# Two graph layers over a 4096x4096 adjacency: mask making on GpSimd, the order of minima and lifts, and the pairing of the last tiles

## The chip, the cores and the metric

The kernel runs on one core of a Trainium2 chip, in one launch. The metric is device time in microseconds (us), lower is better. The engines are named as in the profile: PE is TensorE (PEld its weight loads), DVE is VectorE, ACT is ScalarE, POOL is GpSimd, SP is SyncE, which here only issues DMAs (SPq is its queue). L701 is line 701 of the kernel before.

## The reference, cut to what matters

```python
# x [4096,128], adj [4096,4096] (dense storage, nonzero on the diagonal and in few other places)
coefs = exp(-evals * t)                      # spectral layer; adj stands for the eigenvectors
x = layernorm(x + adj @ (coefs[:, None] * (adj.T @ x)))
Wh = x @ W                                   # attention layer
e  = leaky_relu((Wh @ a[:128])[:, None] + (Wh @ a[128:])[None, :], 0.2)
e  = where((adj > 0) | eye, e, -9e15)
out = layernorm(x + softmax(e, axis=1) @ Wh)
```

All in fp32. A row whose softmax is taken is called a source (src), the other index a destination (dst).

## The kernel before, in words

**Three stages.** The spectral product `adj.T @ x` reads the whole matrix once (L563). The back stage reads it again in eight groups of 512 rows (`g` 0 to 7) and 32 column tiles of 128 (`k`): PE transposes a tile (L701), ACT copies it to SBUF (L914) and DVE makes the low part of a split in two fp32r parts (L997); three products with the filtered rows follow (L605). In group 7 `whole(g, k)` holds: the tile stays in fp32, DVE does nothing for it, and PE does one fp32 product, which the trace shows as two matmul records (L599). Each group also ends the layernorm of the group before, projects it (L627, L633) and keeps its dst values (`keep_dst`).

**Masks.** From each transposed tile an int8 mask is made that is 1 where there is no edge: even `k` on ACT (L884), odd `k` on POOL in two instructions (`close_mask`: L489 clips into a scratch row, L492 scales to 0 or 1). ACT does not overwrite a tile before POOL has made its mask (`masks_pool`). SP writes the masks to DRAM (L364) as pairs of tiles by chunk of 1024 sources. There are four chunks (`c` 0 to 3) and 16 pairs (`j`).

**Shifts.** The softmax is taken against a shift per source that DVE gets from the nearest unmasked dst. A fold task `(c, j)` loads one pair's int8 mask from DRAM into a place (`load_pens`, L383, "pens") and runs two instructions of 128x1024 (`take_nearest`, L1147 in SBUF or L1154 in PSUM). When all 16 pairs of a chunk are folded, PE transposes the minima (`turn_nearest`, L673), DVE reduces them (`find_least`, L1102), PE spreads them (`spread_least`, L682), and DVE makes the shift (`make_shift`: L1110, L1114, and for chunks above 0 L1130, which keeps shift plus src row for POOL in `base_rows`). `turn_nearest` and `spread_least` stand at written tiles in PE's order, so PE waits there.

**Scores.** For each chunk and tile `t` a score tile of 128x1024 is lifted, by DVE in one instruction (L1096), or by ACT and POOL (ACT `bend`, L896; POOL L515) for the tiles in `POOL_TILES[c]`. Chunks 1 and 2 give POOL the odd tiles, chunk 3 those with `t % 5` 2 or 4, chunk 0 none. POOL then issues the accumulating DMA that adds the masks of a pair (`add_mask`, L522, "add"), ACT takes the exponent (L890), and PE multiplies with the values (`attend`, L732: two fp32 products of 512 columns, four records). A tile of chunk c is overwritten by chunk c+1 once it has been attended.

**Chunk 0** starts inside group 7: 24 tiles are lifted against a first shift from 12 pairs, the last 8 against the true one. DVE then rescales the first sum (L1261) and joins the two sums (`join_sums`, L1216).

**Orders written out by hand.** Fold tasks are in one list `TASKS`: those of groups 2 to 7 (`BACK_TASKS`, at the tiles in `FOLD_STEPS`), `FIRST_TASKS` (chunk 0, pairs 12 to 15), `NEXT_TASKS` (chunk 1, pairs 12 to 15), and those inside chunks 1 and 2 (`LATE_TASKS`, at the tiles in `LATE_STEPS`). `pen_place(n)` says into which place task n is loaded. SP issues its DMAs in program order: a load waits until the task that used the place before is folded, and the reload of layernormed rows (`load_x1`, L430) and the writes of results (`write_rows`, L434) stand between the loads.

## Time and profile before

| what | value |
|---|---|
| median of 3 runs | 826.58 us (825.68 to 826.66) |
| profiled execution, its own time | 830.96 us |
| its span | 829.2 us |
| PE, DVE, ACT, POOL busy | 754.2, 667.0, 604.9, 401.6 us |
| mean DMA rate | 297 GB/s |

The profile is of one execution, and its instants are us from the start of its span. Busy PE is not PE at its peak, since matmuls are pipelined. The stages can be told by the line that PE runs: L563 first, L701 with L605 or L599 from 190.3 us, L732 from 520 us.

### The profile page before, as it was taken

How to read it: one execution, taken by the hardware profiler on the slowest of the kernel's cores; microseconds unless marked ns; L12 is line 12 of the kernel's file. 1: busy time of each engine (PE TensorE's matmuls, PEld its weight loads, DVE VectorE, ACT ScalarE, POOL GpSimd, SP SyncE). 2: the span in 40 equal slices, each digit the busy share in tenths (PEclk: the TensorE clock that was granted, in tenths of full speed). 3: DMA queues.
4: the chain of work that ended last, by engine and by line, in shares of the span. 5: the costliest groups of instructions: out<-in, count | busy, mean ns of one | idle time of the engine just before them, and what ended most of it. 6: DMA issues, size and time to landing. Idle time of an engine off the chain costs nothing.

```text
span 829.2 us, 11105 instructions
## 1 busy us (share of the span) xinstructions
PE 754.2 (91%) x3374; PEld 521.3 (63%) x3374; DVE 667.0 (80%) x904; ACT 604.9 (73%) x900; POOL 401.6 (48%) x421
## 2 busy tenths in 40 slices
PE   4999999999999999999999999997478787689994
PEld 4788888888888888878787755443233432244441
DVE  5999999998765868698999799887779949999702
ACT  5788888877787878777777668785268874777674
POOL 1000000005564656578777779411595756589900
PEclk9999999999999999999999999999779999989997
DMA  8999999996888989889899939995599998899993
GB/s 330 417 414 416 416 416 417 416 410 238 264 300 284 325 259 335 270 309 329 289 352 300 303 100 271 280 255 139 143 288 297 297 302 250 222 267 287 287 285 91
DMA packets 100230, 246.07 MB, mean 297 GB/s; under 512 B 5810, under 2 KB 59220, under 8 KB 83796
## 3 DMA queue, kind: packets, MB, share of 16 engines
q1 hardware_dynamic: 90624, 178.28, 59.9%
q0 software_dynamic: 9216, 67.11, 29.7%
q8 instruction: 23, 0.38, 0.2%
q14 instruction: 27, 0.22, 0.1%
q10 hardware_dynamic: 340, 0.08, 0.0%
HBM read 174.15 MB, written 20.97 MB: 235 GB/s over the span
## 4 chain that ended last, share of the span: by engine, by line
PE 49%; DMA 12%; DVE 11%; POOL 11%; issue 11%; ACT 4%; SPq 1%; DVEq 0%; POOLq 0%; ACTq 0%
PE ps L563 21%; PE ps L605 12%; PE ps L701 7%; PE ps L732 5%; DMA late_rows<-mask_dram 5%; DMA mask_dram<-mask 3%; DMA pens<-mask_dram 3%; DVE nearest L1147 3%; POOL mask L492 3%; POOL turned L489 3%; DVE ps L1154 2%; POOL work L522 2%; POOL work L515 1%; DVE late_rows L1096 1%; DVE adjT_low L997 1%
## 5 line engine op out<-in xcount | busy, mean ns | idle before, releaser
L489 POOL TENSOR_SCALAR turned<-adjT_high 128x512 f32<-128x512 f32 x112 | 83.1, 742 | 267.0 <-ACT adjT_high L914 254.7
L997 DVE TENSOR_TENSOR adjT_low<-ps,adjT_high 128x512 fp32r<-128x512 f32 x224 | 149.1, 683 | 51.5 <-ACT adjT_high L914 50.9
L914 ACT ACTIVATE adjT_high<-ps 128x512 fp32r<-128x512 f32 x224 | 131.4, 597 | 55.0 <-PE ps L701 53.0
L997 DVE TENSOR_TENSOR split_low<-work,split_high 128x1024 fp32r<-128x1024 f32 x128 | 156.1, 1225 | 17.2 <-ACT split_high L800 6.3
L800 ACT ACTIVATE split_high<-work 128x1024 fp32r<-128x1024 f32 x128 | 135.4, 1062 | 34.5 <-PE ps L563 26.8
L701 PE MATMUL ps<-ident,work 128*128 128x128 f32 x1024 | 152.9, 272 | 0.0
L701 PEld LDWEIGHTS ps<-ident,work 128*128 128x128 f32 x1024 | 126.6, 140 | 41.7 <-issue 15.8
L732 PE MATMUL ps<-work,values 128*128 128x512 f32 x256 | 119.5, 615 | 27.7 <-ACT work L890 27.5
L732 PE MATMUL ps<-late_rows,values 128*128 128x512 f32 x256 | 116.4, 611 | 7.6 <-ACT late_rows L890 7.6
L492 POOL TENSOR_SCALAR mask<-turned 128x512 int8<-128x512 f32 x128 | 110.8, 866 | 10.6
L605 PE MATMUL ps<-adjT_high,split_high 128*128 128x512 f32 x224 | 107.1, 478 | 4.5 <-DVE adjT_low L997 4.4
L563 PE MATMUL ps<-split_high,adjT_high 128*128 128x512 f32 x256 | 100.5, 393 | 11.0 <-DVE split_low L997 11.0
L890 ACT ACTIVATE work<-work,bias_dst 128x1024 f32<-128x1024 f32 x64 | 70.7, 1142 | 49.3 <-DMA work<-mask_dram 49.3
L732 PEld LDWEIGHTS ps<-work,values 128*128 128x128 f32 x256 | 48.3, 196 | 90.7 <-issue 51.8
L563 PE MATMUL ps<-split_low,adjT_high 128*128 128x512 f32 x256 | 100.1, 391 | 0.0
L563 PE MATMUL ps<-split_high,adjT_low 128*128 128x512 f32 x256 | 100.1, 391 | 0.0
L890 ACT ACTIVATE late_rows<-late_rows,bias_dst 128x1024 f32<-128x1024 f32 x64 | 70.9, 1138 | 30.8 <-DMA late_rows<-mask_dram 30.8
L732 PEld LDWEIGHTS ps<-late_rows,values 128*128 128x128 f32 x256 | 48.8, 195 | 70.0 <-issue 54.5
L605 PE MATMUL ps<-adjT_low,split_high 128*128 128x512 f32 x224 | 88.3, 394 | 0.0
L605 PE MATMUL ps<-adjT_high,split_low 128*128 128x512 f32 x224 | 87.5, 391 | 0.0
L884 ACT ACTIVATE mask<-adjT_high 128x512 int8<-128x512 f32 x112 | 69.9, 624 | 5.6 <-DMA mask_dram<-mask 5.6
L522 POOL DMA_DIRECT2D late_rows<-mask_dram x32 | 37.7, 1240 | 66.7 <-DVE late_rows L1096 66.7
(116 smaller groups left out, 1187.1 us busy)
## 6 DMA issues: line engine op xcount, KB each, us to landing
work<-in_adj SPq DMA_DIRECT2D x64, 1024.0 KB, 11.8
work<-in_adj SPq DMA_DIRECT2D x32, 2048.0 KB, 9.2
work<-mask_dram POOLq DMA_DIRECT2D x32, 1024.0 KB, 10.3
late_rows<-mask_dram POOLq DMA_DIRECT2D x32, 1024.0 KB, 10.3
mask_dram<-mask SPq DMA_DIRECT2D x64, 256.0 KB, 7.1
pens<-mask_dram SPq DMA_DIRECT2D x27, 256.0 KB, 4.0
turned_pens<-mask_dram SPq DMA_DIRECT2D x27, 256.0 KB, 3.9
nearest_pens<-mask_dram SPq DMA_DIRECT2D x10, 256.0 KB, 6.4
```

The source lines that it names most:

```text
L489: nc.gpsimd.tensor_scalar(clipped, turned_part(g, k), TINY, 0.0, ALU.min, ALU.max)\
L492: nc.gpsimd.tensor_scalar(mask[:, batch % MASKS, first:first + GW], clipped, -1.0 / TINY, 1.0, ALU.mult, ALU.add).then_inc(masks_pool, 1)
L522: pool.dma_start(score_pair(j), mask_dram[j, c, :, :, :].rearrange("p i n -> p (i n)"), accum_op=ALU.add).then_inc(mask_added[j], 16)
L563: mm = nc.tensor.matmul(ps[:, 2 * q + b, :], xs[:, s, :], adjs[:, cols], start=(first and s == 0 and n == 0), stop=(last and s == SLOTS - ...
L605: mm = nc.tensor.matmul(ps[:, 4 + g % 2, :], ys[:, m, :], adjs, start=(m == 0 and n == 0), stop=(m == TILES - 1 and n == 2))
L701: mm = nc.tensor.transpose(ps[:, k % 4, u * P:(u + 1) * P], work[:, s, c:c + P], ident[:, :])
L732: mm = nc.tensor.matmul(ps[:, bank + b, :], values[:, t, :], score_tile(t)[:, b * GW:(b + 1) * GW], start=(t in starts), stop=(t in stops))
L800: nc.scalar.activation(piece_parts(q)[0], work[:, s, q * PIECE:(q + 1) * PIECE], ACT.Copy)\
L884: nc.scalar.activation(mask[:, batch % MASKS, first:first + GW], turned_part(g, k), ACT.Relu, bias=1.0, scale=-1.0 / TINY).then_inc(masks_ ...
L890: nc.scalar.activation(score_tile(t), score_tile(t), ACT.Exp, bias=bias_dst[:, t:t + 1], scale=-SCALE)\
L914: nc.scalar.activation(part[:, k % 4, :], ps[:, k % 4, :], ACT.Copy)\
L997: return nc.vector.tensor_tensor(low, whole, high.bitcast(fp32), ALU.subtract)
```

## The change

POOL makes its mask in one instruction (`is_le` 0) straight from the tile, and no scratch row is left; that row becomes a place for pens. In group 6 every fourth tile is whole. The tasks and their places are laid out anew: chunk 1's last pairs are folded around chunk 0's, before the lifts of tiles 18 to 30, and `NEXT_TASKS` is gone. Tasks inside chunk 1 go from 12 to 13 and inside chunk 2 from 15 to 16, and their places from six to four. PE turns the minima of chunk 0 at tile 8 (was 12) and of chunk 1 at tile 16 (was 27), and spreads them at 10 and 18 (were 13 and 28). POOL lifts tiles 27, 29 and 31 of chunk 0, from a kept shift. PE projects the last group's values before its src row. The last four tiles of chunk 3 are attended for the left 512 sources first and then for the right. Loads of pens in the back stage follow a rule (`pens_wanted`) in place of a table, and in group 7 masks are written ahead of them. `HAND_PAIRS` is empty, so `load_hand` is never called.

```diff
     POOL_TILES = {
-        0: (),
+        0: (27, 29, 31),
...
     BACK_TASKS = {
...
-        6: chunk_tasks(0, (8, 9)) + chunk_tasks(1, (8, 9)) + chunk_tasks(2, (0, 1)) + chunk_tasks(0, (10, 11)),
-        7: chunk_tasks(1, (10, 11)) + chunk_tasks(2, (2, 3, 4)),
+        6: chunk_tasks(0, (8, 9)) + chunk_tasks(1, (8, 9)) + chunk_tasks(2, range(THIRD)) + chunk_tasks(0, (10, 11)),
+        7: chunk_tasks(1, (10, 11)) + chunk_tasks(0, (12, 13)),
     }
-    FIRST_TASKS = chunk_tasks(0, range(12, 16))
-    NEXT_TASKS = chunk_tasks(1, range(12, 16))
-    LATE_TASKS = {1: chunk_tasks(2, range(5, 16)) + chunk_tasks(3, (0,)), 2: chunk_tasks(3, range(1, 16))}
+    FIRST_TASKS = chunk_tasks(1, (12, 13)) + chunk_tasks(0, (14, 15)) + chunk_tasks(1, (14, 15))
+    LATE_TASKS = {1: chunk_tasks(2, range(THIRD, PAIRS)), 2: chunk_tasks(3, range(0, PAIRS))}
...
-        6: tuple(range(0, 24, 2)) + (27, 28, 29, 30),
-        7: (6, 7, 8, 11, 14, 15, 16, 19, 22, 23),
+        6: tuple(range(0, 21, 2)) + (22, 24, 25, 27, 28, 29, 30),
+        7: (6, 7, 8, 11, 27, 28, 29, 30),
     }
+    LATE_STEPS = {1: (7, 8, 9, 10, 11, 12, 13, 15, 16, 18, 20, 22, 24),
+                  2: (0, 1, 3, 4, 6, 7, 9, 10, 12, 13, 15, 16, 18, 19, 21, 22)}
...
     def pen_place(n):
-        if n < IN_BACK - len(BACK_TASKS[GROUPS - 1]):
+        if n < IN_SIXTH:
             return n % 5
-        if n == IN_FIRST - 1:
-            return 7
         if n < IN_FIRST:
-            return (0, 1, 4)[n % 3]
-        if n < IN_NEXT:
-            return (0, 1, 5, 6)[n % 4]
-        return (2, 3, 0, 1, 5, 6)[(n - IN_NEXT) % 6]
+            return (0, 1, 4, 7)[(n - IN_SIXTH) % 4]
+        return (2, 3, 0, 1)[(n - IN_FIRST) % 4]
...
     def whole(g, k):
-        return g == GROUPS - 1
+        return g == GROUPS - 1 or (g == GROUPS - 2 and k % 4 == 0)
...
+            n = load_many_pens(max(IN_BACK + 2 - n, 0))
             sp.wait_ge(x1_ready, GROUPS)
...
+            n = load_many_pens(IN_FIRST - n)
...
+            for c in range(1, CHUNKS):
+                for t in range(TILES):
...
+                    if t in LATE_STEPS.get(c, ()):
+                        n = load_many_pens(1)
+                    if (c, t) == (1, 12):
+                        load_x1(1)
+                    if (c, t) == (1, 26):
+                        write_rows(0)
+                        load_x1(2)
+                    if (c, t) == (2, 2):
+                        write_rows(1)
+                        load_x1(3)
...
             def close_mask(g, k):
...
-                nc.gpsimd.tensor_scalar(clipped, turned_part(g, k), TINY, 0.0, ALU.min, ALU.max)\
-                    .then_inc(clipped_made, 1)
-                pool.wait_ge(clipped_made, (g * TILES + k + 1) // 2)
-                nc.gpsimd.tensor_scalar(mask[:, batch % MASKS, first:first + GW], clipped, -1.0 / TINY, 1.0,
-                                        ALU.mult, ALU.add).then_inc(masks_pool, 1)
+                nc.gpsimd.tensor_scalar(mask[:, batch % MASKS, first:first + GW], turned_part(g, k), 0.0, None,
+                                        ALU.is_le).then_inc(masks_pool, 1)
...
                 for t in range(TILES):
-                    attend(c, t)
+                    if c == JOINED and t >= TILES - LAST_TILES:
+                        attend(c, t, (0,))
+                    else:
+                        attend(c, t)
                     if c == 0:
...
                         if t == 4:
+                            project_values(GROUPS - 1)
+                        if t == 7:
                             project_src(GROUPS - 1)
-                        if t == 5:
-                            project_values(GROUPS - 1)
-                        if t == 12:
-                            pe.wait_ge(values_ready, GROUPS)
-                            pe.wait_ge(dst_ready, GROUPS)
+                        if t == 8:
+                            pe.wait_ge(src_ready, GROUPS)
                             turn_nearest(0, 1)
-                        if t == 13:
+                        if t == 10:
                             spread_least(1)
-                        if t == 27:
+                        if t == 16:
                             pe.wait_ge(shift_made, 2)
                             turn_nearest(1, 2)
-                        if t == 28:
+                        if t == 18:
                             spread_least(2)
...
+            for t in range(TILES - LAST_TILES, TILES):
+                attend(JOINED, t, (1,))
             turn_attended(GROUPS - 2)
...
                         if t == 9:
+                            keep_values(GROUPS - 1)
                             keep_src(GROUPS - 1)
-                            keep_values(GROUPS - 1)
+                        if t == 11:
+                            for early in POOL_TILES[0]:
+                                bend(0, early)
...
-            LIFT_STEPS = (9, 10, 12, 13, 17, 18, 20, 21, 25, 26, 28, 29)
+            LIFT_STEPS = (9, 10, 12, 13, 15, 16, 18, 19, 21, 22, 24, 25)
...
+            lifts(12, 13)
             for _ in finish_back(GROUPS - 1):
                 pass
-            for t in (14, 15):
-                lift(0, t)
-            for _ in range(2):
-                take_both(n)
-                n += 1
-            for t in range(16, 20):
-                lift(0, t)
+            lifts(14, 15)
+            take_both(n)
+            lifts(16, 17)
+            take_both(n + 1)
             keep_dst(GROUPS - 1)
...
+            take_both(n + 2)
+            take_both(n + 3)
+            lifts(18, 19)
+            for b in range(2):
+                find_least(1, b)
+            take_both(n + 4)
+            take_both(n + 5)
+            n += len(FIRST_TASKS)
             dve.wait_ge(sumT_ready, GROUPS)
+            for b in range(MASKS):
+                dve.wait_ge(mask_out[b], GROUPS * SLOTS // MASKS * 32)
             make_shift(0, 1)
-            dve.wait_ge(shift_made, 2)
+            lifts(20, 21)
+            for b in range(2):
+                find_least(2, b)
+            lifts(22, 23)
+            keep_shift(0)
             nc.vector.tensor_tensor(first_shift, first_shift, shift, ALU.subtract).then_inc(shift_change, 1)
-            for t in range(EARLY, 28):
-                lift(0, t)
-            for _ in NEXT_TASKS:
-                take_both(n)
-                n += 1
-            for t in range(28, TILES):
-                lift(0, t)
-                if t in (29, 30):
-                    find_least(2, t - 29)
+            lifts(24, 25, 26, 28, 30)
             make_shift(1, 2)
+            keep_shift(1)
```

## Rows read from the trace of the kernel before

**Rows 1.** The page: the span, and the queue of the accumulating DMAs

```profile
span 829.2 us, 11105 instructions
...
q0 software_dynamic: 9216, 67.11, 29.7%
```

**Rows 2.** PE timeline, attention: start, us, line, records [idle before <-releaser]

```profile
585.32 5.32 PE L732 MATMUL ps<-late_rows,values 128*128 128x512 f32 x12
606.09 12.93 PE L732 MATMUL ps<-work,values 128*128 128x512 f32 x24 [15.46 <-ACT work L890]
...
727.82 1.94 PE L673 MATMUL ps<-ident,nearest 128*128 128x128 f32 x8 [6.17 <-DVE nearest L1151]
...
759.18 10.46 PE L732 MATMUL ps<-work,values 128*128 128x512 f32 x24
...
809.48 7.13 PE L732 MATMUL ps<-late_rows,values 128*128 128x512 f32 x16 [0.20 <-ACT late_rows L890]
```

**Rows 3.** Windows: us; busy of PE, PEld, DVE, ACT, POOL; PE clock; DMA share; GB/s

```profile
590.00:600.00 10.00, 0.63 (x2) 0.00 (x0) 9.70 (x10) 0.00 (x0) 10.00 (x6) 0.69 0.52 151
...
610.00:620.00 10.00, 10.00 (x26) 4.55 (x25) 5.50 (x7) 7.65 (x8) 10.00 (x7) 0.96 1.03 287
```

**Rows 4.** DVE timeline, attention: shifts, the join, ends of folds, waits

```profile
550.27 1.42 DVE L1110 SCALAR_TENSOR_TENSOR base_rows<-ps,slope_src 128x512 f32<-128x512 f32 x2 [1.03 <-PE ps L682]
...
585.52 1.42 DVE L1110 SCALAR_TENSOR_TENSOR base_rows<-ps,slope_src 128x512 f32<-128x512 f32 x2 [6.75 <-PE ps L682]
...
596.15 0.69 DVE L1216 TENSOR_TENSOR turned<-ps,turned 128x512 f32<-128x512 f32 x1
...
619.49 0.18 DVE L1197 RECIPROCAL one_over_sum<-ps 128x4 f32<-128x4 f32 x1 [4.37 <-PE ps L612]
...
658.39 1.23 DVE L1130 TENSOR_TENSOR base_rows<-ps,slope_src 128x1024 f32<-128x1024 f32 x1
...
682.34 2.71 DVE L1154 SCALAR_TENSOR_TENSOR ps<-pens,minus_dst,ps 128x1024 f32<-128x1024 int8 x2 [8.53 <-DMA pens<-mask_dram]
...
726.39 1.28 DVE L1151 SCALAR_TENSOR_TENSOR nearest<-pens,minus_dst,ps 128x1024 f32<-128x1024 int8 x1
```

**Rows 5.** Window of the back stage, group 6, columns as in rows 3

```profile
430.00:470.00 40.00, 38.01 (x224) 30.37 (x223) 38.69 (x59) 29.72 (x59) 29.99 (x31) 1.00 0.91 298
```

**Rows 6.** PE timeline: transposes of neighbouring tiles, split in group 6, whole in 7

```profile
462.14 0.60 PE L701 MATMUL ps<-ident,work 128*128 128x128 f32 x4
...
463.27 0.60 PE L701 MATMUL ps<-ident,work 128*128 128x128 f32 x4
...
506.01 0.60 PE L701 MATMUL ps<-ident,work 128*128 128x128 f32 x4
...
507.30 0.60 PE L701 MATMUL ps<-ident,work 128*128 128x128 f32 x4
```

**Rows 7.** Groups by line: line engine op xcount | busy, mean ns | idle before

```profile
L997 DVE TENSOR_TENSOR adjT_low<-ps,adjT_high 128x512 fp32r<-128x512 f32 x224 | 149.1, 683 | 51.5 <-ACT adjT_high L914 50.9
...
L492 POOL TENSOR_SCALAR mask<-turned 128x512 int8<-128x512 f32 x128 | 110.8, 866 | 10.6
...
L515 POOL TENSOR_TENSOR work<-base_rows,work 128x1024 f32<-128x1024 f32 x22 | 62.4, 2945 | 14.1 <-DVE base_rows L1130 14.1
...
L489 POOL TENSOR_SCALAR turned<-adjT_high 128x512 f32<-128x512 f32 x112 | 83.1, 742 | 267.0 <-ACT adjT_high L914 254.7 <-DMA mask_dram<-mask 9.3 <-POOL mask L492 3.0
...
L1096 DVE SCALAR_TENSOR_TENSOR work<-slope_src,slope_dst,ps 128x1024 f32<-128x1024 f32 x26 | 32.2, 1274 | 0.0
```

**Rows 8.** POOL timeline: L492 alone, L489 beside DVE, chunk 0's last add

```profile
346.89 0.62 POOL L492 TENSOR_SCALAR mask<-turned 128x512 int8<-128x512 f32 x1
...
502.20 1.39 POOL L489 TENSOR_SCALAR turned<-adjT_whole 128x512 f32<-128x512 f32 x1 [0.15 <-POOL mask L492]
...
579.06 0.86 POOL L522 DMA_DIRECT2D late_rows<-mask_dram  x1 [5.36 <-DVE late_rows L1096]
```

**Rows 9.** DMA issues, window 600:650: count, KB each, median us to landing

```profile
pens<-mask_dram SPq DMA_DIRECT2D x3, 256.0 KB, 24.1
```

More of the change, by code:

```diff
@@ L405, in _ @@
                     sp.wait_ge(adjT_psum, g * TILES + (s + 1) * KP)
-                    if (g, s) == (GROUPS - 1, SLOTS - 1):
+                    if g == GROUPS - 1:
                         write_mask(g, s)
-                    for _ in range(PENS_LOADED.get(g, (0,) * SLOTS)[s]):
+                    while n < pens_wanted(n, g, s):
                         load_pens(n)
@@ L730, in attend @@
                     pe.wait_ge(values_ready, t // G + 1)
-                for b in range(2):
+                for b in sides:
                     mm = nc.tensor.matmul(ps[:, bank + b, :], values[:, t, :],
```

159 lines of the change are left out of this document (87 added, 72 removed).

## The prediction, made before the changed kernel was run

> **What bounds the kernel now.** The stages have different limits, so the shares of busy time do not answer this. I read the page first, then PE's timeline through the attention stage, since PE has the last long work, and then DVE's and POOL's at each place where PE stood idle.
>
> The span is 829.2 us [rows 1]. The profiled execution took 830.96 us, 4.4 us above the median of 826.58 us. The sum is made against 830.96 and then set against the median.
>
> PE's timeline shows where the time can be had. Chunk 0's last attends end at 590.6 (585.32 + 5.32), and chunk 1's begin at 606.09 after 15.5 us idle [rows 2]. From chunk 3's transposed minima at 727.82, which PE had waited 6.2 us for, there is hardly a gap: attends of chunk 3 from 759.18, of its last four tiles from 809.48 [rows 2]. So from the last fold of chunk 3 (726.39 + 1.28 = 727.7 [rows 4]) to the end it takes 829.2 - 727.7 = 101.5 us, nearly all of it PE. What moves that fold moves the end. An add takes 829.2 x 29.7% / 64 = 3.85 us of all 16 DMA engines [rows 1], and an attended pair takes PE some 7.13 / 2 = 3.6 us [rows 2], so in chunk 3 DMA is close behind PE.
>
> The fold is set by DVE, back to chunk 0. DMA is at 0.52 of its capacity in 590 to 600, where nothing is ready to be added, against 1.03 at 610 [rows 3]. DVE made chunk 1's shift at 585.52 after 6.75 us of waiting for PE's spread, joined the sums by 596.8 (596.15 + 0.69), waited 4.37 us at 619.49 for rows that PE turned late, kept chunk 2's shift by 659.6 (658.39 + 1.23) and stood 8.53 us before 682.34 for a load of pens [rows 4]. The rest of 597 to 727 is lifts and folds in written order.
>
> **The change, part by part.**
>
> *POOL's mask.* Two instructions become one, 128 times. Alone L492 takes 0.62 us; beside DVE's work L489 takes 1.39 [rows 8]; the means are 866 and 742 ns [rows 7]. No row shows `is_le`. It writes int8 as L492 does and is one pass, so I take L492's 0.62 alone and 0.87 on the mean; the bounds are 0.62 and 0.866 + 0.742 = 1.61, what the two took together. That saves POOL 0.74 us for every two tiles, and nearly twice that beside DVE. In groups 0 to 6 that is off the path and costed at nothing: PE, or DVE in the full groups, covers it; without that cover it would still be a gain. In group 7 the early adds go out some 3 us sooner, but DVE's lifts gate the adds after them.
>
> *Group 6.* PE was busy 38.01 of 40 us and DVE 38.69 [rows 5], so DVE holds PE up there by about 2 us. The change takes eight low parts of 683 ns from DVE [rows 7], 5.5 us, and gives it one task more, 2.7 us. PE's pitch is 1.13 us for a split tile and 1.29 for a whole one [rows 6], which adds 8 x 0.16 = 1.3 us. Net of the two, and with one task less in group 7: **-1 us**, bounds 0 and -4.
>
> *Chunk 0 on DVE.* A task's two folds take 2.71 us [rows 4], a lift 1.27 [rows 7]. Ahead of chunk 0's shift there stand six tasks instead of four, counted from group 7's end (+5.4), and four lifts less (-5.1), so that shift stays near 550. After it DVE has the shift's own 2.8 us, nine lifts (11.4), the minima, a kept shift and the difference (about 1.3 each, like the 1.23 at 658.39 [rows 4]), then about 3 us of waiting for PE to reach tile 16: chunk 1's shift comes near 571 instead of 585.5.
>
> *What is late next.* Not all of these 14 us are won. POOL's three lifts of chunk 0 wait for the kept shift (about 561) and take 2.95 us each [rows 7], and each holds the add behind it. The last add then goes out near 572.5 instead of 579.1 [rows 8]. Before, attends ended 11.5 us after it; behind four adds in a row I allow 2 us more, so 586 instead of 590.6. DVE meets two waits early in chunk 1: `scale_first_sum`, for an ACT copy behind the exponent of tile 28, and `join_sums`, for all of chunk 0's attends. Eight of chunk 1's lifts and all its folds are queued behind these, and POOL's adds behind the lifts. The join would end near 588 instead of 596.8. Of these 9 us I take back 2: loads for (1, 14) and (1, 15) stand in SP's order behind the last mask writes and the write of `x1_dram`. **-7 us**, bounds -3 and -11.
>
> *Chunk 1.* It folds 13 tasks instead of 12: **+2.7** (chunk 2's shift is then kept near 659.6 - 1 - 7 + 2.7 - 4.4 = 650). The wait of 4.37 us at 619.49 [rows 4] was for tile 5's transposes; adds of chunk 1 start with its shift, some 14 us sooner, while DVE is only 7 us early, so PE is ahead: **-4.4**, bounds -4.4 and 0.
>
> *Chunk 2.* 16 tasks instead of 15: **+2.7**. Before the wait that ended at 682.34 [rows 4], SP had issued the first results, the reload of rows and pens together. The order stays nearly the same, and the places go from six to four. In the full stretch a load of pens landed after 24.1 us [rows 9] with up to six in flight, 4 us each, which four places can feed too. In its favour: chunk 1's first seven tasks now nearly follow one another, so its adds come about one per 6.7 us, and DMA has room when results and rows are moved. I take **-5** of the 8.53, bounds -8.5 and +2.
>
> The trace has the loads of pens waiting beside adds while DMA was full. The Trainium skill ("DMA: Bandwidth & Descriptors", Queues, rings and completion order) says that each DMA engine round-robins between queues by packets. By that rule a load of pens pays for an add's packets for as long as adds are queued, whatever its own size, and fewer places would not help it; the third rival below is that case.
>
> *The tail.* The last four tiles are attended half by half. The right halves, 4 x 7.13 / 16 x 2 = 3.6 us [rows 2], all come after the last left half, where one whole tile, 1.8 us, stood before; the left sum's copy on ACT, about 1 us with its hand-over, hides beside them: **+0.7**, bounds -1 and +1.7.
>
> *At nothing.* The bends and the projection's order on ACT (ACT had waits in chunk 0), and the rule for loads in groups 1 to 6, as they come a slot early or at the same one. Their cover gone, an idle PE slot of 1 us or so appears for each.
>
> Sum: -1 - 7 + 2.7 - 4.4 + 2.7 - 5 + 0.7 = **-11.3 us**. The profiled execution would be 830.96 - 11.3 = 819.7, the median 826.58 - 11.3 = **815.3 us**.
>
> **The rivals.**
>
> *All of the earlier shift is kept.* The join is 11 us early, group 6 gives 4, the pens' wait goes altogether: -4 - 11 + 2.7 - 4.4 + 2.7 - 8.5 + 0.7 = -21.8, so 804.8. For it: DMA was half idle before 600. Against: the join hangs on the last add. Chance 0.15.
>
> *The gain is eaten in chunk 0.* Pens for the six tasks come late behind mask and row writes, or PE's waits at tiles 8 and 16 hold chunk 0; the join is 3 us early and chunk 2's wait stays: -1 - 3 + 2.7 - 4.4 + 2.7 + 0.7 = -2.3, so 824.3. Chance 0.17, of which 0.05 is within 0.2% of before.
>
> *The loads of pens become the bound (slower).* Its place is chunk 2. With four loads in flight and 24.1 us to landing [rows 9], a task comes every 6 us. DVE's own pace is (727.7 - 682.3) / 12 = 3.8 us for a task with its lifts [rows 4]. Twelve of the 16 tasks at 6 us and four at 3.8 make 87 us from a kept shift at 650, so the last fold comes at 737, against 727.7; with the tail's 0.7 that is +10, so 836.6. It decides once tasks come slower than (727.7 - 650) / 16 = 4.9 us each. For it: the 8.53 us of waiting, with two places more. Against: the queue was full then, and chunk 1's adds now come slower. Chance 0.1.
>
> *It does not do what it says.* `is_le` on POOL could run as slow as the pair, 1.61 us; then the kernel keeps the gains of the attention stage: -11.3 + 1 = -10.3, inside the forecast.
>
> **How the numbers follow.** The forecast's case has 0.58. The range starts at the first rival, 805, and ends at 827, about no change, which takes in the second rival and most of the terms' high bounds together (0 - 3 + 2.7 - 4.4 + 2.7 + 0 + 1.7 = -0.3), and leaves the third out. About 0.2% is what a measurement of this kernel can tell from no change, 1.7 us. Faster: 0.58 + 0.15 + 0.12 = 0.85, from which I take 0.03 for waits that I did not see. Same 0.06, slower 0.12.
>
> **What would show it.** Right: POOL's line for masks once per odd tile at 0.6 to 0.9 us; chunk 1's transposed minima on PE before 560 and its shift on DVE near 571; the join near 588 to 590; no wait near the reciprocal of chunk 1; chunk 2's shift kept near 650; chunk 3's last fold near 716; 101 to 103 us from there to the end. Wrong: DVE standing for pens for more than 8 us in chunk 2, a join after 594, or a DMA share below 0.8 through chunks 1 and 2 with DVE full, which would say that DVE's order and not DMA sets the pace.

## The result and the profile after

The changed kernel took **822.46 us** (median of 19 runs, 817.68 to 827.56). The kernel before, run beside it, took 834.58 us (19 runs, 825.68 to 838.46). The ratio is 0.9889 with a 95% interval of 0.9859 to 0.9919: faster by 9.3 us, or 1.1%. The three runs shown at first had a median of 826.58, and against that it is only 4.1 us. Executions of both kernels spread by more than 1% in one series, so from here on only ratios to runs on the same chip count. The profiled execution took 824.67 us with a span of 822.9, 6.3 less than the 829.2 of [rows 1].

The page after, with the rows that answer to [rows 1, 7]:

```profile
span 822.9 us, 10866 instructions
...
q0 software_dynamic: 9216, 67.11, 30.1%
...
L518 POOL TENSOR_SCALAR mask<-adjT_high 128x512 int8<-128x512 f32 x112 | 179.8, 1607 | 270.7 <-ACT adjT_high L954 250.1
```

The one comparison costs POOL 1607 ns on the mean, against 866 + 742 = 1608 for the two instructions that it replaces. Nothing was saved there on the mean.

DVE's timeline after (start, us, engine, line, operation; idle before it and the releaser in brackets), for [rows 4]:

```profile
535.25 2.70 DVE L1193 SCALAR_TENSOR_TENSOR nearest<-turned_pens,minus_dst,nearest 128x1024 f32<-128x1024 int8 x2 [2.98 <-DMA turned_pens<-mask_dram]
...
539.59 1.28 DVE L1193 SCALAR_TENSOR_TENSOR nearest<-turned_pens,minus_dst,nearest 128x1024 f32<-128x1024 int8 x1 [1.63 <-DMA turned_pens<-mask_dram]
...
562.05 1.29 DVE L1147 TENSOR_REDUCE least<-ps 128x4 f32<-128x512 f32 x2 [5.33 <-PE ps L705]
...
565.64 1.22 DVE L1176 TENSOR_TENSOR base_rows<-ps,slope_src 128x1024 f32<-128x1024 f32 x1
...
586.36 4.83 DVE L1307 TENSOR_TENSOR turned<-turned 128x1024 f32<-128x1024 f32 x1 [6.12 <-ACT turned L998]
591.12 2.46 DVE L1141 SCALAR_TENSOR_TENSOR work<-slope_src,slope_dst,ps 128x1024 f32<-128x1024 f32 x2
...
594.22 0.69 DVE L1262 TENSOR_TENSOR turned<-ps,turned 128x512 f32<-128x512 f32 x1
595.87 1.29 DVE L1195 TENSOR_SCALAR ps<-turned_pens,minus_dst 128x1024 f32<-128x1024 int8 x1 [0.97 <-DMA turned_pens<-mask_dram]
...
646.08 1.22 DVE L1204 TENSOR_TENSOR nearest<-ps,nearest 128x1024 f32<-128x1024 f32 x1
...
657.82 1.42 DVE L1155 SCALAR_TENSOR_TENSOR base_rows<-ps,slope_src 128x512 f32<-128x512 f32 x2 [4.73 <-PE ps L714]
...
660.61 1.23 DVE L1176 TENSOR_TENSOR base_rows<-ps,slope_src 128x1024 f32<-128x1024 f32 x1
...
722.03 1.28 DVE L1197 SCALAR_TENSOR_TENSOR nearest<-turned_pens,minus_dst,ps 128x1024 f32<-128x1024 int8 x1
```

L1147 is `find_least`, L1176 `keep_shift`, L1307 `scale_first_sum`, L1262 the join, L1204 and L1197 the last folds of chunks 2 and 3. The reader sees two waits for pens in chunk 0, one for PE's transposed minima, the shift kept at 566.9 (565.64 + 1.22), a scaling that takes 4.83 us, the join done at 594.9, 0.97 us of waiting for pens behind it, and no wait for pens in chunk 2. In the kernel before, chunk 2's last fold and the task of chunk 3 that stood behind it were:

```profile
644.46 1.22 DVE L1158 TENSOR_TENSOR nearest<-ps,nearest 128x1024 f32<-128x1024 f32 x1
...
647.20 1.28 DVE L1149 TENSOR_SCALAR ps<-nearest_pens,minus_dst 128x1024 f32<-128x1024 int8 x1
```

PE's timeline after, for [rows 2] (L705 transposes minima, L714 spreads them, L764 attends):

```profile
582.12 11.07 PE L764 MATMUL ps<-late_rows,values 128*128 128x512 f32 x24 [0.36 <-ACT late_rows L926]
593.03 7.06 PE L764 MATMUL ps<-work,values 128*128 128x512 f32 x16
...
647.45 1.94 PE L705 MATMUL ps<-ident,nearest 128*128 128x128 f32 x8 [13.32 <-DVE nearest L1204]
649.18 6.82 PE L764 MATMUL ps<-late_rows,values 128*128 128x512 f32 x12
655.84 1.95 PE L714 MATMUL ps<-ident,least 128*128 128x128 f32 x16
...
725.18 6.37 PE L764 MATMUL ps<-late_rows,values 128*128 128x512 f32 x12
```

The same two places in the kernel before, the minima of chunk 2 and the three tiles attended behind those of chunk 3:

```profile
645.83 1.06 PE L673 MATMUL ps<-ident,nearest 128*128 128x128 f32 x8 [2.72 <-DVE nearest L1158]
...
729.55 7.41 PE L732 MATMUL ps<-late_rows,values 128*128 128x512 f32 x12
```

The hole of 15.5 us ahead of chunk 1 is closed. At tile 16 of chunk 1, where PE waits for DVE's last fold of chunk 2, it stood 2.7 us before and stands 13.3 us now.

Windows after (start:end, us, then busy time of PE, PEld, DVE, ACT, POOL, granted clock, DMA share, GB/s); the first answers to [rows 5]:

```profile
430.00:470.00 40.00, 39.96 (x233) 30.82 (x231) 36.99 (x55) 30.32 (x59) 30.80 (x17) 1.00 0.92 315
640.00:647.00 7.00, 0.00 (x0) 0.00 (x0) 6.70 (x12) 2.19 (x2) 5.42 (x4) 0.50 1.04 300
647.00:657.00 10.00, 9.55 (x31) 5.79 (x32) 5.16 (x6) 4.39 (x10) 5.87 (x5) 0.74 0.94 255
```

In group 6 PE is now full and DVE has 3 us to spare. After PE's 13.3 us of idling the granted clock is at 0.50, the 1.2 GHz level, and three attended tiles take 6.82 us; chunk 0's six in the row at 582.12 take 11.07, so three take about 5.5.

Five stretches account for the span, each from these rows and those of [rows 1, 4]. The prediction has one sum from the join to chunk 2's kept shift, so one forecast stands for the second and third row:

| Stretch | before | after | difference | forecast |
|---|---|---|---|---|
| start to the join | 596.8 | 594.9 | -1.9 | -8 |
| join to chunk 2's last fold | 48.9 | 52.4 | +3.5 | -1.7 |
| from there to chunk 2's kept shift | 13.9 | 14.5 | +0.6 | in the row above |
| from there to chunk 3's last fold | 68.1 | 61.5 | -6.6 | -2.3 |
| from there to the end | 101.5 | 99.6 | -1.9 | +0.7 |
| sum | 829.2 | 822.9 | -6.3 | -11.3 |

### The profile page after: what moved, and what is told of

It reads as the page before. It is cut to its first block and busy times, and to the rows that moved or that the text cites. A ratio compares the mean times of both kernels' runs of the same rounds, so it can differ in the third digit from the quotient of the medians.

```text
span 822.9 us, 10866 instructions
## 1 busy us (share of the span) xinstructions
PE 752.6 (91%) x3366; PEld 520.8 (63%) x3366; DVE 655.3 (80%) x894; ACT 607.7 (74%) x903; POOL 409.4 (50%) x296
## 5 line engine op out<-in xcount | busy, mean ns | idle before, releaser
L518 POOL TENSOR_SCALAR mask<-adjT_high 128x512 int8<-128x512 f32 x112 | 179.8, 1607 | 270.7 <-ACT adjT_high L954 250.1
L1042 DVE TENSOR_TENSOR adjT_low<-ps,adjT_high 128x512 fp32r<-128x512 f32 x216 | 143.8, 684 | 57.9 <-ACT adjT_high L954 57.3
L954 ACT ACTIVATE adjT_high<-ps 128x512 fp32r<-128x512 f32 x216 | 126.2, 598 | 48.4 <-PE ps L733 44.4
L764 PE MATMUL ps<-work,values 128*128 128x512 f32 x256 | 116.6, 607 | 9.5 <-ACT work L926 9.5
L764 PE MATMUL ps<-late_rows,values 128*128 128x512 f32 x256 | 115.9, 607 | 5.1 <-ACT late_rows L926 5.1
L630 PE MATMUL ps<-adjT_high,split_high 128*128 128x512 f32 x216 | 103.2, 478 | 2.9 <-DVE adjT_low L1042 2.6
L764 PEld LDWEIGHTS ps<-work,values 128*128 128x128 f32 x256 | 48.2, 194 | 69.7 <-issue 51.8
L764 PEld LDWEIGHTS ps<-late_rows,values 128*128 128x128 f32 x256 | 48.7, 195 | 68.0 <-issue 53.4
L630 PE MATMUL ps<-adjT_low,split_high 128*128 128x512 f32 x216 | 85.2, 394 | 0.0
L630 PE MATMUL ps<-adjT_high,split_low 128*128 128x512 f32 x216 | 84.4, 391 | 0.0
L920 ACT ACTIVATE mask<-adjT_high 128x512 int8<-128x512 f32 x104 | 65.2, 627 | 12.6 <-DMA mask_dram<-mask 12.6
L541 POOL TENSOR_TENSOR late_rows<-base_rows,late_rows 128x1024 f32<-128x1024 f32 x25 | 70.8, 2910 | 0.1
L541 POOL TENSOR_TENSOR work<-base_rows,work 128x1024 f32<-128x1024 f32 x22 | 61.1, 2841 | 10.9 <-DVE base_rows L1176 10.9
## 6 DMA issues: line engine op xcount, KB each, us to landing
work<-in_adj SPq DMA_DIRECT2D x64, 1024.0 KB, 11.6
```

The source lines that it names most:

```text
L518: nc.gpsimd.tensor_scalar(mask[:, batch % MASKS, first:first + GW], turned_part(g, k), 0.0, None, ALU.is_le).then_inc(masks_pool, 1)
L541: nc.gpsimd.tensor_tensor(halves(score_tile(t)), base_rows[:, c % 2, :, :], halves(score_tile(t)), ALU.subtract).then_inc(lifted_pool, 1)
L630: mm = nc.tensor.matmul(ps[:, 4 + g % 2, :], ys[:, m, :], adjs, start=(m == 0 and n == 0), stop=(m == TILES - 1 and n == 2))
L764: mm = nc.tensor.matmul(ps[:, bank + b, :], values[:, t, :], score_tile(t)[:, b * GW:(b + 1) * GW], start=(t in starts), stop=(t in stops))
L920: nc.scalar.activation(mask[:, batch % MASKS, first:first + GW], turned_part(g, k), ACT.Relu, bias=1.0, scale=-1.0 / TINY).then_inc(masks_ ...
L954: nc.scalar.activation(part[:, k % 4, :], ps[:, k % 4, :], ACT.Copy)\
```

## The experiments

**1. The comparison alone, in the kernel before.**

```diff
-  tensor_scalar(clipped, turned_part(g, k), TINY, 0.0, ALU.min, ALU.max)
-  tensor_scalar(mask[...], clipped, -1.0 / TINY, 1.0, ALU.mult, ALU.add)
+  tensor_scalar(mask[...], turned_part(g, k), 0.0, None, ALU.is_le)
```

> The kernel before with POOL's two mask instructions replaced by the one comparison, nothing else. Theory A (the comparison costs what the pair did: 1607 ns on the mean in the changed kernel against 742 + 866 ns, and 1.48 us at its shortest): no change, within 1 us, POOL's mask line near 1.6 us on the mean, group 7 ends within 0.5 us of 518.6. Rival B (POOL saves a hand-over and an issue for each odd tile, so early adds go out sooner): 1 to 3 us faster than before, last add of chunk 0 some 2 us earlier. My prediction's step had the mean at 0.87 us.

Measured: 0.9995 [0.9959, 1.003], and on its page:

```profile
L487 POOL TENSOR_SCALAR mask<-adjT_high 128x512 int8<-128x512 f32 x112 | 179.3, 1603 | 274.6 <-ACT adjT_high L909 260.6
```

The comparison is as slow as the pair in this kernel too, and gains nothing that can be measured.

**2. A cheap operation in its place, in the kernel after.** The clip alone is written as int8. This leaves out the masking of odd tiles: their masks are all 0.

```diff
-  tensor_scalar(mask[...], turned_part(g, k), 0.0, None, ALU.is_le)
+  tensor_scalar(mask[...], turned_part(g, k), TINY, 0.0, ALU.min, ALU.max)
```

> The changed kernel with POOL's comparison replaced by one clip (min, max) from the fp32 tile to int8, so that the odd tiles' masks are all 0; it leaves out the masking of odd tiles and tells only the time of a cheap single pass. Theory A (the comparison itself is what is slow on POOL): the mask line falls to a shortest time of 0.62 us and a mean near 0.9; the kernel gains 0 to 2 us, since POOL is seldom waited for (ACT waited 3.3 us in all for it). Rival B (reading the fp32 tile that PE and ACT also use, or writing int8 from it, is what is slow): the line stays near 1.49 us at its shortest and the time is unchanged.

Measured: 0.986 [0.9814, 0.9906].

```profile
L518 POOL TENSOR_SCALAR mask<-adjT_high 128x512 int8<-128x512 f32 x112 | 80.9, 723 | 367.1 <-ACT adjT_high L954 343.1
```

Same input, same int8 output, two operations for one, and under half the time: the comparison is what costs. But with 99 us less on POOL the kernel is within the interval of the unaltered one. POOL's masks are off the path as far as this can be measured, so the mis-sized price did not make the miss.

**3. Chunk 0: lifts ahead of the folds that wait.** DVE's lifts of tiles 18 to 21 stand ahead of the folds of (0, 14) and (0, 15), and those of 22 and 23 ahead of chunk 1's minima.

> The changed kernel with DVE's lifts of tiles 18 to 21 moved ahead of the folds of (0,14) and (0,15), and those of 22 and 23 ahead of the minima of chunk 1. Theory A (chunk 0's attends end late because tiles 18 to 23 are lifted behind folds that themselves wait 5.1 us for pens, and the join hangs on these attends): the pens' wait of 5.1 us is filled, adds of tiles 18 to 21 go out 10 us earlier, chunk 0's last attend ends 3 to 5 us earlier than 593.0, the join 3 to 4 us earlier than 594.9, the kernel 2 to 4 us faster than the changed one. Rival B (the join hangs on the last four adds, which wait for the kept shift, not on tiles 18 to 23): chunk 0's end moves by under 1 us unless the shift moves, and the time stays within 1 us.

Measured: 0.9896 [0.9853, 0.9939]. The wait for pens came later (3.23 us before 549.33) and PE's minima were waited for in two places (2.12 and 2.41 us); the join came at 592.8. Moving lifts moves the waits, and the 2 to 4 us of theory A did not come.

**4. Minima later in PE's order.** In chunks 1 and 2, `turn_nearest` stands at tile 21 and `spread_least` at 23, instead of 16 and 19.

```diff
-  if t == 16 and c + 1 < CHUNKS:   # turn_nearest
+  if t == 21 and c + 1 < CHUNKS:
-  if t == 19 and c + 1 < CHUNKS:   # spread_least
+  if t == 23 and c + 1 < CHUNKS:
```

> The changed kernel with the minima of chunks 2 and 3 transposed at tile 21 (was 16) and spread at tile 23 (was 19) of chunks 1 and 2. Theory A (PE stands 13.3 and 10.6 us at tile 16 for the last fold with attends ready behind it, comes out of it at the lower clock, and the spread behind three more attends holds DVE's shift 4.7 and 3.7 us): those waits fall to under 3 us, PE's clock stays at 1.0, both shifts come 2 to 4 us earlier after their last fold, the kernel is 3 to 7 us faster than the changed one. Rival B (from chunk 2 on the adds bound it: DMA is at 1.04 through chunk 3): PE's idle time only moves behind, and the time stays within 1.5 us.

Measured: 0.9841 [0.9796, 0.9887]. PE's hole is gone from its timeline:

```profile
639.67 5.40 PE L764 MATMUL ps<-late_rows,values 128*128 128x512 f32 x8 [2.15 <-ACT late_rows L926]
644.91 1.04 PE L705 MATMUL ps<-ident,nearest 128*128 128x128 f32 x8
```

From chunk 2's last fold to its kept shift it took 12.0 us instead of 14.5; in chunk 3 14.5 against 14.1, since `find_least` then waits 2.5 us for PE. By the ratios it is 4 us faster than the kernel after, as theory A has it, though the intervals overlap; experiments 12 and 14 repeat it.

**5. The kernel after once more.**

> The changed kernel unaltered, beside the kernel before and the three others of this set, so that small differences are read on one chip. Expected: 0.985 to 0.992 of the time before. It tells besides which instants repeat: the join came at 594.9, 592.8, 590.5 and 590.2 us in four profiles with the same code up to there or nearly so, after waits for pens of 5.1, 3.2, 1.7 and 0.5 us; if these waits are chance the join comes anywhere in 589 to 595, if 594.9 is the rule it repeats within 1 us.

Measured: 0.9863 [0.9809, 0.9916], span 816.7. The waits for pens in chunk 0 were 1.2 us instead of 4.6 and the join came at 588.5 instead of 594.9. From there the stretches of the table were 52.4, 14.9, 61.5 and 99.4 us, as in the first profile to within 0.4.

**6. One more task ahead of chunk 1.** As 4, and the fold task (2, 3) moved from chunk 1 into group 7.

```diff
-  7: chunk_tasks(1, (10, 11)) + chunk_tasks(0, (12, 13)),
+  7: chunk_tasks(1, (10, 11)) + chunk_tasks(2, (THIRD,)) + chunk_tasks(0, (12, 13)),
```

> The changed kernel with the minima at tiles 21 and 23 as in the run before, and with fold task (2,3) moved from chunk 1 to tiles 20 and 23 of group 7, where DVE stood idle for 5.2 us. Theory A (from the join to the last fold of chunk 2 DVE is the bound: 13 tasks and 9 lifts, 52.4 us): one task and the lift behind it less, so that stretch falls to 48.5 us, chunk 2's shift is kept 3 us earlier against the join, and the kernel is 2 to 4 us faster than with the minima at 21 alone, 6 to 8 faster than the changed one. Rival B (adds bound chunk 1: DMA at 1.04 to 1.06 for most of it): the last fold moves but the attends do not, and the time stays within 1 us of the one with the minima at 21.

Measured: 0.9928 [0.9897, 0.996], 6.1 us above experiment 5 on the same chip.

```profile
541.69 2.70 DVE L1193 SCALAR_TENSOR_TENSOR nearest<-turned_pens,minus_dst,nearest 128x1024 f32<-128x1024 int8 x2 [11.69 <-DMA turned_pens<-mask_dram]
```

The stretch from the join to chunk 2's last fold was 48.0 us, so the task's price on that path is right. But each later task's place and load moved with it, the pens for chunk 0 came 11.7 us late, and the join fell to 601.2, so the gain that theory A forecast did not come. This is my second rival (late pens in chunk 0) made large.

**7. The last tiles attended whole.** The half-by-half order of the last four tiles is undone.

> The changed kernel with the last four tiles attended whole, as before. My prediction's step had the halves cost 0.7 us. Theory A (by the profiles, the end comes 11.6 us after PE's last attend instead of 12.6, and PE's attends end no later): whole tiles cost 0.5 to 1.5 us more, the end comes 12.6 us after the last attend. Rival B (the step as predicted): whole tiles are 0.7 us faster.

Measured: 0.986 [0.981, 0.9909]. From chunk 3's last fold (719.3) to the end (818.5) it took 99.2 us, against 99.3 to 99.6 with halves (experiments 5 and 13 and the first profile). The halves save 1.0 us behind the last attend (11.6 against 12.6) and lose 1.2 to 1.6 us ahead of it. They are not what shortened the end.

**8. The order of transfers in chunk 2, in the kernel before.** The second write of results and reload of rows go out after six loads of pens, not three.

```diff
-  n = load_many_pens(3)
+  n = load_many_pens(6)
```

> The kernel before with SP's second write of results and the reload of rows behind it put after three more loads of pens; nothing else. Theory A (DVE's waits for pens in chunk 2, 11.0 us in all with one of 8.53, come from these two transfers being ahead of the pens in SP's queue while adds fill DMA): the waits fall to under 3 us, chunk 3's last fold comes 6 to 9 us earlier and the kernel is 4 to 9 us faster than before, by which the order alone gives more than half of what the change gave. Rival B (DMA is full there with adds, 1.04 to 1.08, so pens are late whatever stands ahead of them): the waits stay over 8 us and the time within 2 us.

Measured: 0.999 [0.9958, 1.0022]. The wait moved three tasks on:

```profile
693.01 2.71 DVE L1154 SCALAR_TENSOR_TENSOR ps<-turned_pens,minus_dst,ps 128x1024 f32<-128x1024 int8 x2 [8.63 <-DMA turned_pens<-mask_dram]
```

**9. Four places instead of six, in the kernel before.**

```diff
-  return (2, 3, 0, 1, 5, 6)[(n - IN_NEXT) % 6]
+  return (2, 3, 0, 1)[(n - IN_NEXT) % 4]
```

> The kernel before with four places (2, 3, 0, 1) for the pens of chunks 2 and 3 instead of six; the order of the tasks, of the loads and of all else stays. It asks what took away the wait of 8.5 us for pens in chunk 2 (rows 4), which the kernel after no longer has. Theory A (fewer loads in flight): with four places the wait shrinks to under 3 us and the time falls by 4 to 6 us, ratio 0.993 to 0.995. Theory B (the adds' pace: in the kernel before, the adds of chunk 1 come late and in one row, so that the queue is full when the loads are issued; the places don't matter): the wait stays at 6 to 10 us at the same task or moves a task or two, ratio 0.998 to 1.003. Theory C (my third rival, fewer places make a load of pens late for each task): more waits of 1 to 2 us at each task in chunk 2, ratio above 1.005.

Measured: 0.9975 [0.994, 1.001].

```profile
630.96 2.71 DVE L1154 SCALAR_TENSOR_TENSOR ps<-pens,minus_dst,ps 128x1024 f32<-128x1024 int8 x2 [8.48 <-DMA pens<-mask_dram]
```

The wait came in chunk 1 instead of chunk 2, of the same size. Neither the order nor the number of places removes it, which is nearest to theory B. The loads of pens themselves landed sooner than the 24.1 us of [rows 9]; DMA issues in 600 to 650:

```profile
turned_pens<-mask_dram SPq DMA_DIRECT2D x5, 256.0 KB, 8.6
pens<-mask_dram SPq DMA_DIRECT2D x4, 256.0 KB, 14.0
```

Theory C, my third rival, shows nowhere.

**10. Group 6 without its relief.** All its tiles are split again, in the kernel after.

```diff
-  return g == GROUPS - 1 or (g == GROUPS - 2 and k % 4 == 0)
+  return g == GROUPS - 1
```

> The kernel after with group 6 as before, all its tiles split in a high and a low part (eight low parts of about 0.69 us more on DVE). My prediction costed this relief together with one task more at -1 us (bounds 0 and -4). Theory A (DVE holds PE in group 6): the relief alone is 8 x 0.69 = 5.5 us of DVE less 1.3 us of PE; without it the last transposes of the back stage come 2 to 4 us later and the time is 2 to 4 us longer, ratio to before 0.990 to 0.994 where the kernel after has 0.986 to 0.989. Theory B (ACT, the transfers of the masks or POOL's comparison hold the stage as much as DVE does): under 1.5 us of difference, ratio 0.985 to 0.990.

Measured: 0.9923 [0.9881, 0.9965]. The window of [rows 5]:

```profile
430.00:470.00 40.00, 39.19 (x238) 32.21 (x237) 38.67 (x60) 30.32 (x60) 28.43 (x18) 1.00 0.93 314
```

DVE is as full as before the change. The last transposes began at 519.3, against 511.6 to 517.4 in the eleven profiles with the relief. All of this is as theory A has it, but weakly: the interval touches those of the kernel after, and in four profiles of the kernel before and its variants (experiments 1, 8, 9) the same instant lies anywhere between 513.7 and 519.6.

**11. The scaling of the first sum at tile 6.** As 4, and `scale_first_sum` stands directly ahead of the join.

> The kernel after with its minima transposed at tile 21 and spread at tile 23, and the scaling of chunk 0's first sum moved from chunk 1's tile 2 to tile 6, directly ahead of the join, so that DVE makes its lifts of tiles 4 and 6 while ACT copies the first sum. In all profiles of the kernel after, the scaling, two operands in SBUF on DVE, ended 1.09 us behind the end of one of POOL's lifts and took 4.4 to 5.1 us, against 1.31 before, where it met the end of a lift. Theory A (the scaling can't run while POOL's lift does and waits for it): the two lifts are made in the gap and not behind it; the scaling still begins when ACT's copy is done and ends where it did or up to 3 us later, the join is then bound by chunk 0's last attends and ends 0.5 to 2 us sooner against chunk 0's last attend; POOL has lift 8's row sooner. Time against the next run: -0.5 to -2.5 us. Theory B (the 4.8 us come from DVE's own instruction and have nothing to do with POOL): the scaling takes 4.8 us wherever it stands, also where no lift of POOL's runs beside it.

Measured: 0.9928 [0.9893, 0.9964], 9.6 us above experiment 12 on the same chip: the expected gain did not come. DVE's and POOL's timelines of this kernel (L541 is POOL's lift):

```profile
582.79 11.61 DVE L1307 TENSOR_TENSOR turned<-turned 128x1024 f32<-128x1024 f32 x1 [3.42 <-ACT turned L998]
...
594.60 0.69 DVE L1262 TENSOR_TENSOR sumT<-ps,turned 128x512 f32<-128x512 f32 x1 [0.20 <-DVE turned L1307]
```

```profile
580.27 3.34 POOL L541 TENSOR_TENSOR work<-base_rows,work 128x1024 f32<-128x1024 f32 x1
...
583.18 3.66 POOL L541 TENSOR_TENSOR work<-base_rows,work 128x1024 f32<-128x1024 f32 x1
...
586.11 3.97 POOL L541 TENSOR_TENSOR work<-base_rows,work 128x1024 f32<-128x1024 f32 x1
...
589.03 4.28 POOL L541 TENSOR_TENSOR work<-base_rows,work 128x1024 f32<-128x1024 f32 x1
```

The scaling ended at 594.40, 1.09 us behind the last of POOL's lifts (589.03 + 4.28 = 593.31). With its two lifts made first, DVE had given POOL two more to run in a row, and the scaling, begun inside the lift of 580.27, stood until four of them had ended; in the kernel after it stood until two had. The case for theory A is that the scaling waits for POOL's lifts; its forecast of the time was wrong, since I had not counted on a longer row. Not all of the 9.6 us is the scaling: in this profile the last transposes came 3.7 us later than in that of experiment 12, and DVE waited 3.64 us for pens behind the join instead of 0.80.

**12 to 14. Which is the better version.** Experiment 12 is 4 once more beside 10 and 11; 13 is the kernel after and 14 is 4 again, on one chip.

> The kernel after with minima transposed at tile 21 and spread at tile 23 once more, beside the kernel that also moves the scaling, so that the two can be compared on one chip. Theory A (PE's waits at tile 16 cost 2 to 3 us in chunk 1 and about nothing in chunk 2): ratio 0.983 to 0.986. Theory B (they cost nothing, DVE's order is the bound): as the kernel after, 0.986 to 0.989.

> The kernel after, unaltered, beside the same kernel with its minima transposed at tile 21 on the same chip. Theory A (each execution gets its own start of chunk 0: the waits for the pens of (0, 12) to (0, 15), 0.5 to 4.6 us so far, set the join, between 588 and 595 us): ratio 0.986 to 0.990, and in its profile the join ends 1 to 2 us later than 588 for each us that DVE stood for pens before 545. Theory B (the join does not follow these waits): a join after 593 with less than 1 us of such waits, or before 590 with more than 3 us.

> The kernel after with minima transposed at tile 21 and spread at tile 23. Theory A (PE's wait of 13.3 us at tile 16 of chunk 1, the attends at the lower clock behind it and the spread behind three attends cost 2 to 3 us): 1.5 to 4 us under the kernel after of the same chip, and from chunk 2's last fold to its kept shift 12.0 us or less against 14.5 to 14.9. Theory B (the difference seen so far is from one execution to another): within 1 us of the kernel after.

| Kernel | median us | ratio, 95% | span | join done |
|---|---|---|---|---|
| 12, minima at 21 | 816.61 | 0.980 [0.976, 0.984] | 811.2 | 587.8 |
| 13, after | 821.88 | 0.9867 [0.9838, 0.9896] | 817.4 | 589.7 |
| 14, minima at 21 | 815.89 | 0.9807 [0.9767, 0.9847] | 812.9 | 586.7 |

Experiment 14 is 6.0 us under 13. From chunk 2's last fold to its kept shift it took 12.2 us (639.4 to 651.6) against 14.8. So the gain has the sign and place that theory A gives it, and both of its figures were missed: 6.0 is more than the 4 forecast at most, 12.2 a little more than the 12.0 named. The ratio of experiment 12 too lies below theory A's 0.983. Theory B, within 1 us, does not fit.

From the join to the end the profiles with the minima at 16 (the kernel after and experiments 2, 3, 5, 7, 10, 13) took 227.5 to 228.4 us, and those with the minima at 21 and nothing else changed (4, 12, 14) took 223.4 to 226.2. So the place of the minima is worth 1.3 to 5 us there, 3 on the mean. By the ratios of the medians the difference is 4 to 7 us; what it is beyond the profiles' 3 is open.

Theory A of experiment 13 holds, and it can be read from all profiles. The join stands at a nearly fixed distance behind the last transposes of the back stage, plus what DVE waited for pens in chunk 0:

| Profiles | last transposes begin | waits for pens ahead of the join | from there to the join |
|---|---|---|---|
| before, 1, 8, 9 | 513.7 to 519.6 | 0 to 0.6 | 82.1 to 82.7 |
| 2, 10, 12, 14 | 512.4 to 519.3 | 0 to 0.7 | 74.1 to 74.6 |
| 4, 5, 7, 13 | 511.6 to 515.2 | 1.2 to 2.3 | 75.3 to 77.9 |
| 3 | 514.8 | 3.2 | 78.0 |
| after | 514.6 | 4.6 | 80.3 |
| 6 | 515.2 | 11.7 | 86.0 |

Experiment 11, with 78.6 us, is left out for its moved scaling. Without waits the new order of chunk 0 is thus worth about 8 us. In the first profile of the kernel after the two loads for (0, 14) and (0, 15), issued at 520.1, landed after 17.0 us (the median of the two); in experiment 12, issued at 519.2, after 11.9. DMA's share in the ten us from 525 was 1.06 and 1.05. Why the landing differs from one execution to another is open.

## Why the prediction was right or wrong, step by step

**POOL's mask: wrong, and without effect.** I took 0.87 us on the mean from L492, the nearest row; it is 1.61, my upper bound, and so outside the 0.6 to 0.9 that I named as a sign of being right. The pair that it replaces was made of operations of another kind. The case "as slow as the pair" has come true, and I had priced it at 1 us of the total; experiment 2 shows no effect that can be measured.

**Group 6: right as far as the runs tell.** With the relief PE is busy 39.96 of the 40 us and DVE 36.99; without it DVE is full again, and the kernel slower by an amount that the intervals do not quite separate (experiment 10). That the back stage ended no earlier in the first profile (last transposes at 514.6, before 514.1) is within what executions of one kernel differ by.

**The join: the first step that failed, -1.9 instead of -8.** The step is "nine lifts (11.4), the minima, a kept shift and the difference ..., then about 3 us of waiting for PE", with the 2 us that I took back for late loads of (1, 14) and (1, 15). The late pens were those of (0, 14) and (0, 15), for which I had costed nothing: 2.98 + 1.63 us, and 5.33 instead of 3 for PE. The shift was kept at 566.9, not 561, and POOL's lifts and the adds behind them wait for that one. Five adds then went out from 566 to 577, and at my estimate of 3.85 us each of all DMA engines [rows 1] the last of them could not land before about 585. "A join after 594" was one of my own signs of being wrong, and it came true. In other executions the step holds: where the waits for pens were 0 to 2.3 us (experiments 2, 4, 5, 7, 12, 13, 14) the join came at 586.7 to 590.5, near the 588 to 590 of the forecast. So the second rival, which I gave 0.17, takes up to 7 us of it in some executions.

**"No wait near the reciprocal of chunk 1" and the 4.4 us: right.** The trace has none.

**Chunk 1's folds: right, if counted to the kept shift.** I wrote one task more, and from the join to chunk 2's kept shift DVE folds 13 tasks instead of 12. The table cuts this sum in two. Ahead of chunk 2's last fold there are two tasks and one lift more (2 x 2.7 + 1.2 = 6.6 us; less the 4.4 and plus the 0.97 for pens that is +3.2, where +3.5 was measured). Behind it there are one task, that of chunk 3 at 647.20 in the kernel before, and one lift less.

**PE at tile 16: the second step that failed, put at nothing.** In the sum "659.6 - 1 - 7 + 2.7 - 4.4 = 650" no term stands for PE. I had placed PE's wait for minima in chunk 0 only. In chunk 1 PE reached tile 16 some 13 us ahead of the fold, its granted clock fell to 0.50, and the spread behind three attends then held DVE for 4.73 us; with 0.94 for the minima that is 4.7 us more than the 0.95 before. Then 2.7 - 4.4 + 1.0 + 4.7 = +4.0, where +4.1 was measured from the join to the kept shift and -1.7 forecast. The wait repeats: it is 4.5 to 5.1 us in the other six profiles with the minima at 16. Experiments 4, 12 and 14 price it, at about 3 us of the time.

**Chunk 2's pens: larger than forecast.** -6.6 instead of -2.3. Not only the 8.53 us went, but all four waits for pens of the kernel before, 11.0 us; I had left the three small ones out:

```profile
661.13 2.71 DVE L1154 SCALAR_TENSOR_TENSOR ps<-turned_pens,minus_dst,ps 128x1024 f32<-128x1024 int8 x2 [0.32 <-DMA turned_pens<-mask_dram]
665.50 2.71 DVE L1154 SCALAR_TENSOR_TENSOR ps<-turned_pens,minus_dst,ps 128x1024 f32<-128x1024 int8 x2 [1.66 <-DMA turned_pens<-mask_dram]
...
669.92 2.71 DVE L1154 SCALAR_TENSOR_TENSOR ps<-pens,minus_dst,ps 128x1024 f32<-128x1024 int8 x2 [0.52 <-DMA pens<-mask_dram]
```

Less one task (2.7), one lift (1.2) and one pass of statistics (0.8) more, that is -6.3. It repeats: from the join to chunk 3's last fold DVE waited 7.6 to 11.0 us for pens in the four profiles of the kernel before and its variants, and 0.6 to 1.3 in all of the kernel after and its variants but experiment 11 (3.6). DMA issues of the kernel after in 600 to 650 (count, KB each, median us to landing), for [rows 9]:

```profile
turned_pens<-mask_dram SPq DMA_DIRECT2D x5, 256.0 KB, 5.5
pens<-mask_dram SPq DMA_DIRECT2D x5, 256.0 KB, 6.8
```

They land in 5.5 to 6.8 us instead of 24.1; with four places alone (experiment 9) it was 8.6 to 14.0. Two of the eight adds that POOL issued in a row before, one per 2.9 us, where DMA needs 3.85, and two of those after, from 600 to 620 us one per 6.65 us behind DVE's folds:

```profile
595.29 0.88 POOL L522 DMA_DIRECT2D work<-mask_dram  x1
...
598.20 1.20 POOL L522 DMA_DIRECT2D work<-mask_dram  x1
```

```profile
606.71 0.89 POOL L548 DMA_DIRECT2D work<-mask_dram  x1 [3.37 <-DVE work L1141]
...
613.36 0.89 POOL L548 DMA_DIRECT2D work<-mask_dram  x1 [3.38 <-DVE work L1141]
```

I had said that DMA would have room. Its share over 600 to 650 was 1.00 after, against 1.05 before, so the room is small; what changed is the row of adds, which stands in experiments 1, 8 and 9 as well. Experiments 8 and 9 take the order and the places out as causes, each by itself. That the adds' pace is what remains is argued from these rows and not shown by a run of its own.

The Trainium skill ("DMA: Bandwidth & Descriptors", Queues, rings and completion order) says that each DMA engine round-robins between queues by packets. From that I had said that fewer places would not help. For DVE's wait experiment 9 agrees: 8.48 and 1.38 us with four places, against 11.0. For the time to landing it does not: with four places and the same row of adds that fell to 8.6 to 14.0 us. No run here shows the order in which the engines took the packets.

**The tail: wrong sign, -1.9 instead of +0.7.** Experiment 7 shows that the halves are worth nothing that can be measured, inside my bounds of -1 to +1.7. About 1 us of the 1.9 lies between chunk 3's last fold and its kept shift (15.1 before, 14.1 after). DVE waits for PE's spread there in both, and PE's three attended tiles ahead of the spread took 7.41 us before and 6.37 after. Behind the kept shift the first profiles differ by what the halves save at the end. But experiment 7 without halves is as fast, with 1.5 us less between the spread and the last attend than before, and for that no run gives a cause.

**The whole.** The forecast of 11.3 us stands against 9.3 by the ratio and 6.3 between the two profiles; the forecast median of 815.3 was 7 us too low. Between the profiles, errors of +6 (the join) and +6 (from there to chunk 2's kept shift) met errors of -4 (chunk 2) and -3 (the tail). That these partly cancel is luck. The forecast's direction and its main cause, DVE's path back to chunk 0, were right. My 0.2% for what a measurement can tell from no change was too small: the intervals here are 0.3% to 0.5% to each side.

## What to carry to other kernels

When a stretch is cut at an instant, count what stands on each side of it: here two tasks more ahead of the last fold were one task more to the kept shift, and only the second sum says what the move cost. When work is taken from an engine's path, look at once for the written place at which another engine will now arrive too early, and move that too; here that was worth 1 to 5 us in the profiles, where the whole change gave 9. And before a first profile's miss is explained, profile the same kernel again: a wait of 4.6 us was 0 to 2.3 in most of the others. Before a load's wait is blamed on its order or its buffers, compare how fast the other transfers are issued with how fast they drain.

## What the runs showed of the hardware

**A comparison on POOL is slow.** `is_le` from fp32 to int8, 128x512, took 1489 ns in the median of 112 and 1607 on the mean; min and max together, on the same operands, 612 and 723. The two instructions that it replaced took 614 + 618 ns in the median, so where nothing slowed them the pair was the faster of the two.

**DVE with two operands in SBUF stands behind POOL's lifts.** In all eleven profiles with the changed order of chunk 0 and the scaling at tile 2 it took 4.4 to 5.2 us, with its end 1.09 to 1.10 us behind the end of one of POOL's lifts; with a longer row of lifts (experiment 11), 11.61 us, until four had ended. DVE's own lifts, which read PSUM as well, ran beside POOL's at 1.23 to 1.27 us each. In the four profiles of the kernel before and its variants the scaling took 1.31 to 1.32 us. It began 0.2 us ahead of a lift's end and ended 1.08 to 1.09 behind it, so it got in at that first end. Why it was let in there, and after the change only behind a further lift, is not shown. The Trainium skill ("SBUF — State Buffer", SBUF: two separate sides) says that a DVE instruction with two SBUF inputs and a GpSimd instruction that reads SBUF lock each other out, and that whichever starts first has the port for the whole instruction. The trace agrees that the one waits for the other, with 11.61 us in experiment 11. But by one instruction each the scaling would have got in at the next lift's end, and it was kept out over several.
